# First expert layer of a fused network on Trainium2: features split 128 and 64, weights in parts of four blocks, loop written out, one weight table

## What was changed

A first-layer block is cut into a matmul over 128 features (`whole`) and one over 64 (`rest`). For even blocks the 128 are features 0 to 127 and the 64 stand on partitions 64 to 127; for odd blocks the 128 are features 64 to 191 and the 64 stand on partitions 0 to 63. The transposed tokens are kept in two overlapping views of 128 features. TensorE works in parts of four blocks, which run across the borders of chunks: four `whole` matmuls, four `rest` matmuls, then the second layer of the part before. PSUM of the first layer grows from two banks to four, two blocks to a bank, and the hidden buffers from three to eight; gelu waits for whole parts. Two chunks are transposed ahead instead of one. The two weight tables become one with 2502 floats a row, gathered by one indirect DMA. The loop over chunks is written out. The index table loses a column.

```diff
-            for at, n in ((2, GF), (3, w2_rows)):
-                link(nc.vector.tensor_scalar(table[:, :, at], ch_expert[:], float(n), part[:, 0:1], ALU.mult, ALU.add))
+            link(nc.vector.tensor_scalar(table[:, :, 2], ch_expert[:], 128.0, part[:, 0:1], ALU.mult, ALU.add))
...
-def ahead(i, s, n):
-
-    i, s = i + (s + n) // SL, (s + n) % SL
-    return None if isinstance(i, int) and SL * i + s >= NCHK else (i, s)
-
-
-def in_rounds(eng, step):
-
-    for s in range(SL):
-        step(0, s)
-    with eng.Fori(1, NCHK // SL - 1) as i:
-        for s in range(SL):
-            step(i, s)
-    for s in range(SL):
-        step(NCHK // SL - 1, s)
-
...
-        NR = 3
-        B1, B2 = M0 * D, M0 * D + M0
+        PART = 4
+        NPART = NCHK * M0 // PART
+        NR = 2 * PART
+        W2 = (M0 + M0 // 2) * 128
+        B1, B2 = W2 + M0 * D, W2 + M0 * D + M0
...
-        w1_rows, w2_rows = c["w1"], c["w2"]
-        at = [sb(f"at{s}", [128, 4], I32) for s in range(SL)]
+        at = [sb(f"at{s}", [128, 3], I32) for s in range(SL)]
         x = [[sb(f"x{s}{a}", [128, RW]) for a in range(2)] for s in range(SL)]
-        w1 = [sb(f"w1{s}", [GF, G * H0]) for s in range(SL)]
-        w2 = [sb(f"w2{s}", [128, B2 + D]) for s in range(SL)]
-        xt = [sb(f"xt{s}", [GF, G, PC]) for s in range(2)]
+        w = [sb(f"w{s}", [128, B2 + D]) for s in range(SL)]
+        xt = [sb(f"xt{s}", [128, 2, PC]) for s in range(2)]
         hid = [sb(f"hid{k}", [128, PC]) for k in range(NR)]
         one = sb("one", [128, 1])
...
-        p_h = ctx.enter_context(nc.psum_tensor("s0_p_h", [128, 2, 512], F32))
+        p_h = ctx.enter_context(nc.psum_tensor("s0_p_h", [128, 4, 512], F32))
         p_y = ctx.enter_context(nc.psum_tensor("s0_p_y", [128, 2, 512], F32))
-        p_xt = p_x[0:GF, 0:G * PC].rearrange("p (g t) -> p g t", g=G)
+        p_xt = p_x[:, 0:2 * PC].rearrange("p (v t) -> p v t", v=2)
...
+        def sums(ch, k):
+
+            n = M0 * ch + k
+            return p_h[:, n // PART % 2 * 2 + n % 2, n % PART // 2 * PC:(n % PART // 2 + 1) * PC]
+
+        def hidden(ch, k):
+
+            return hid[(M0 * ch + k) % NR]
...
+            def gather(ch):
+                s = ch % SL
                 pool.wait_ge(at_ready, ch + 1)
                 carry(0, ch)
                 for a in range(2):
                     nc.gpsimd.indirect_dma_start(x[s][a][:], None, rows[:, :],
                                                  bass.IndirectOffsetOnAxis(ap=at[s][:, a:a + 1], axis=0)
                                                  ).then_inc(x_in[s], 16)
-                nc.gpsimd.indirect_dma_start(w1[s][:], None, w1_rows[:, :],
-                                             bass.IndirectOffsetOnAxis(ap=at[s][0:GF, 2:3], axis=0)
-                                             ).then_inc(w1_in[s], 16)
-                nc.gpsimd.indirect_dma_start(w2[s][:], None, w2_rows[:, :],
-                                             bass.IndirectOffsetOnAxis(ap=at[s][:, 3:4], axis=0)
-                                             ).then_inc(w2_in[s], 16)
-
-            def step(i, s):
-                ch = SL * i + s
+                nc.gpsimd.indirect_dma_start(w[s][:], None, c["w"][:, :],
+                                             bass.IndirectOffsetOnAxis(ap=at[s][:, 2:3], axis=0)
+                                             ).then_inc(w_in[s], 16)
+
...
+            def indices(ch):
+                wait_reuse(dve, scattered, 32 * (ch - SL + 1))
+                nc.vector.tensor_copy(at[ch % SL][:], table[:, ch, :]).then_inc(at_ready, 1)
+
+            def copy_xt(ch):
+                if ch < NCHK:
+                    dve.wait_ge(turned, ch + 1)
+                    nc.vector.tensor_copy(xt[ch % 2][:], p_xt).then_inc(xt_copied, 1)
+
...
-                nxt = ahead(i, s, 1)
-                if nxt:
-                    copy_xt(*nxt)
+                copy_xt(ch + 2)
...
-            def step(i, s):
-                ch = SL * i + s
-                act.wait_ge(w2_in[s], 16 * i + 16)
+            for ch in range(NCHK):
+                s = ch % SL
+                act.wait_ge(w_in[s], 16 * (ch // SL) + 16)
                 for k in range(M0):
-                    act.wait_ge(first_done, M0 * ch + k + 1)
-                    wait_reuse(act, second_done, M0 * ch + k - NR + 1)
-                    nc.scalar.activation(hid[k % NR][:], p_h[:, k % 2, 0:PC], ACT.Gelu_apprx_tanh,
-                                         bias=w2[s][:, B1 + k:B1 + k + 1]).then_inc(gelu_done, 1)
-
-            in_rounds(act, step)
+                    n = M0 * ch + k
+                    act.wait_ge(first_done, n // PART + 1)
+                    wait_reuse(act, second_done, n - NR + 1)
+                    nc.scalar.activation(hidden(ch, k)[:], sums(ch, k), ACT.Gelu_apprx_tanh,
+                                         bias=w[s][:, B1 + k:B1 + k + 1]).then_inc(gelu_done, 1)
 
...
-            def turn(i, s):
-                pe.wait_ge(x_in[s], 32 * i + 32)
-                wait_reuse(pe, xt_copied, SL * i + s)
-                for a in range(2):
-                    for g in range(G):
-                        mm = nc.tensor.transpose(p_xt[:, g, a * 128:(a + 1) * 128], x[s][a][:, g * GF:(g + 1) * GF],
-                                                 t["ident"][:])
+            def turn(ch):
+                s = ch % SL
+                pe.wait_ge(x_in[s], 32 * (ch // SL) + 32)
+                wait_reuse(pe, xt_copied, ch)
+                for v in range(2):
+                    for a in range(2):
+                        mm = nc.tensor.transpose(p_xt[:, v, a * 128:(a + 1) * 128],
+                                                 x[s][a][:, v * 64:v * 64 + 128], t["ident"][:])
                 mm.then_inc(turned, 1)
 
-            def first(i, s, k):
-                ch = SL * i + s
-                if k == 0:
-                    pe.wait_ge(xt_copied, ch + 1)
-                    pe.wait_ge(w1_in[s], 16 * i + 16)
-                wait_reuse(pe, gelu_done, M0 * ch + k - 1)
-                for g in range(G):
-                    mm = nc.tensor.matmul(p_h[:, k % 2, 0:PC], w1[s][:, g * H0 + k * 128:g * H0 + (k + 1) * 128],
-                                          xt[s % 2][:, g, :], start=(g == 0), stop=(g == G - 1))
+            def blocks(q):
+
+                return [(n // M0, n % M0) for n in range(PART * q, PART * q + PART)]
+
+            def first(q):
+
+                wait_reuse(pe, gelu_done, PART * (q - 1))
+                for n, (ch, k) in enumerate(blocks(q)):
+                    if k == 0:
+                        pe.wait_ge(xt_copied, ch + 1)
+                        pe.wait_ge(w_in[ch % SL], 16 * (ch // SL) + 16)
+                    nc.tensor.matmul(sums(ch, k), w[ch % SL][:, k * 128:(k + 1) * 128], xt[ch % 2][:, k % 2, :],
+                                     start=(n < 2), stop=False, skip_group_check=True)
+                for ch, k in blocks(q):
+                    half = slice(64 - 64 * (k % 2), 128 - 64 * (k % 2))
+                    mm = nc.tensor.matmul(sums(ch, k), w[ch % SL][half, (M0 + k // 2) * 128:(M0 + k // 2 + 1) * 128],
+                                          xt[ch % 2][half, 1 - k % 2, :], start=False, stop=True,
+                                          skip_group_check=True)
                 mm.then_inc(first_done, 1)
 
-            def second(i, s, k):
-                ch = SL * i + s
-                if k == 0:
-                    pe.wait_ge(w2_in[s], 16 * i + 16)
-                    wait_reuse(pe, y_ready, ch - 1)
-                pe.wait_ge(gelu_done, M0 * ch + k + 1)
-                for a in range(2):
-                    mm = nc.tensor.matmul(p_y[:, s % 2, a * D:(a + 1) * D], hid[k % NR][:, a * 128:(a + 1) * 128],
-                                          w2[s][:, k * D:(k + 1) * D], start=(k == 0 and a == 0), stop=(k == M0 - 1),
-                                          skip_group_check=True)
-                mm.then_inc(second_done, 1)
-
-            def step(i, s):
-                nxt = ahead(i, s, 1)
-                for k in range(M0):
-                    if k + 1 < M0:
-                        first(i, s, k + 1)
-                    elif nxt:
-                        first(*nxt, 0)
-                    second(i, s, k)
-                    if k == 2 and nxt:
-                        turn(*nxt)
-
-            turn(0, 0)
-            first(0, 0, 0)
-            in_rounds(pe, step)
+            def second(q):
+                for ch, k in blocks(q):
+                    if k == 0:
+                        wait_reuse(pe, y_ready, ch - 1)
+                    pe.wait_ge(gelu_done, M0 * ch + k + 1)
+                    for a in range(2):
+                        mm = nc.tensor.matmul(p_y[:, ch % 2, a * D:(a + 1) * D],
+                                              hidden(ch, k)[:, a * 128:(a + 1) * 128],
+                                              w[ch % SL][:, W2 + k * D:W2 + (k + 1) * D],
```

(101 more changed lines are left out.)

## The program it belongs to

```
logits = xf @ gate_weight.T                                  # xf: layer norm of h, 5248 tokens x 192
scores = softmax(logits).T                                   # 8 experts x 5248 tokens
vals, idx = top_k(scores.reshape(-1), 2 * 5248)              # 10496 pairs of expert and token are kept
gate = zeros(E * S).at[idx].add(vals).reshape(E, S)
h   = gelu(einsum('sd,edh->esh', xf, w1) + b1, approximate)  # 192 -> 768 hidden
out = einsum('esh,ehd->esd', h, w2) + b2                     # 768 -> 192
y   = einsum('es,esd->sd', gate, out)                        # added to h
```

## Where the time went without the edit

| | before |
|---|---|
| median of 3 runs | 2450.56 us |
| lowest, highest | 2437.61, 2457.73 us |
| profiled execution: its time | 2454.76 us |
| profiled execution: its span | 2452.7 us |
| mean granted TensorE clock | 0.907 |
| PE, PEld busy | 85%, 70% |
| DVE, ACT, POOL busy | 52%, 32%, 39% |
| software DMA queue | 100.93 MB, 16.5% of 16 engines |

### Profiler output for the unedited kernel

The page is one execution under the profiler, slowest core; times in us unless marked ns, Lnnn a source line. Parts: engine busy times, 40 slices in busy tenths (PEclk is TensorE's granted clock), DMA queues, the critical chain, the costliest instruction groups (busy, mean ns, idle before and its releaser), DMA issues. The chain is left out here.

```text
span 2452.7 us, 61575 instructions
## 1 busy us (share of the span) xinstructions
PE 2082.8 (85%) x23048; PEld 1717.6 (70%) x23048; DVE 1273.1 (52%) x3166; ACT 789.1 (32%) x1997; POOL 959.3 (39%) x1374
## 2 busy tenths in 40 slices
PE   4699999999514899999967999999999973686993
PEld 3588888887313799999966887888888862244662
DVE  6367777777557122222214565566665557442444
ACT  0134444443200222222223443444444431113551
POOL 5123333332100777777742222222222211573444
PEclk9679999999655899999987999999999996788996
DMA  8200000000204777677731111101111113122335
GB/s 172 63 14 25 25 25 24 24 25 24 76 3 145 209 176 179 171 182 173 177 70 32 31 30 31 32 26 32 32 32 28 32 37 111 62 70 78 100 98 223
DMA packets 125694, 190.09 MB, mean 78 GB/s; under 512 B 20014, under 2 KB 104348, under 8 KB 124893
## 3 DMA queue, kind: packets, MB, share of 16 engines
q0 software_dynamic: 40512, 100.93, 16.5%
q1 hardware_dynamic: 83550, 86.98, 12.2%
q10 hardware_dynamic: 1536, 0.89, 0.1%
HBM read 137.55 MB, written 60.12 MB: 81 GB/s over the span
## 5 line engine op out<-in xcount | busy, mean ns | idle before, releaser
L2018 PE MATMUL s_p_h<-s_xt,s_w 96*128 96x256 f32 x1152 | 298.8, 381 | 2.7 <-DMA s_w<-in_f_w,s_at 2.7
L941 ACT ACTIVATE a_ex<-a_p_s,a_ntop 128x164 f32<-128x164 f32 (+1 forms) x512 | 168.6, 396 | 382.2 <-DVE a_ntop L864 382.2
L864 DVE TENSOR_REDUCE a_ntop<-a_p_s 128x3 f32<-128x492 f32 x192 | 116.6, 607 | 269.2 <-PE a_p_s L1033 217.6
L1995 ACT ACTIVATE s_hid<-s_p_h,s_w 128x256 f32<-128x256 f32 x288 | 136.5, 474 | 321.4 <-PE s_p_h L2018 321.3
L2029 PE MATMUL s_p_y<-s_w,s_hid 128*128 128x192 f32 x1152 | 236.1, 327 | 0.3 <-ACT s_hid L1995 0.3
L2018 PEld LDWEIGHTS s_p_h<-s_xt,s_w 96*128 96x128 f32 x1152 | 209.5, 191 | 19.5 <-issue 3.1
L2029 PEld LDWEIGHTS s_p_y<-s_w,s_hid 128*128 128x128 f32 x1152 | 204.3, 190 | 16.4 <-issue 1.0
L347 DVE TENSOR_TENSOR a_outer<-a_p_e,a_v0x 128x984 f32<-128x984 f32 x128 | 151.4, 1183 | 99.1 <-ACT a_v0x L432 62.8
L1023 PE MATMUL a_p_s<-a_qk,a_qh_a 128*32 128x164 f32 x2688 | 181.8, 309 | 4.1 <-issue 4.1
L1023 PE MATMUL a_p_s<-a_qk,a_qh_b 128*32 128x164 f32 x1344 | 180.5, 307 | 0.0
L1931 POOL DMA_INDIRECT h<-s_y,s_at x96 | 152.3, 1587 | 35.6 <-issue 35.0
(11 more groups left out here) (340 smaller groups left out, 4409.6 us busy)
## 6 DMA issues: line engine op xcount, KB each, us to landing
slots<-in_a_pad SPq DMA_DIRECT2D x32, 272.8 KB, 3.1
s_x<-slots SPq DMA_DIRECT2D x45, 194.0 KB
a_hb<-h SPq DMA_DIRECT2D x128, 63.0 KB
a_hres<-h SPq DMA_DIRECT2D x128, 63.0 KB
s_back<-picked SPq DMA_DIRECT2D x12, 576.0 KB, 8.4
f_h<-h SPq DMA_DIRECT2D x8, 768.0 KB, 10.3
rows<-f_rows SPq DMA_DIRECT2D x1, 4100.0 KB
h<-a_hnew SPq DMA_DIRECT2D x64, 63.0 KB
```

The source lines that it names most:

```text
L864: nc.vector.tensor_reduce(ntop[0:rows, QG * k:QG * k + n], p_s[0:rows, k % 2, 0:n * T].rearrange("p (i t) -> p i t", i=n), AX, ALU.max, ne ...
L941: a = nc.scalar.activation(ex[k % 3][0:rows, sl, :], p_s[0:rows, k % 2, sl * T:(sl + 1) * T], ACT.Exp, bias=ntop[0:rows, at:at + 1])
L1995: nc.scalar.activation(hid[k % NR][:], p_h[:, k % 2, 0:PC], ACT.Gelu_apprx_tanh, bias=w2[s][:, B1 + k:B1 + k + 1]).then_inc(gelu_done, 1)
L2018: mm = nc.tensor.matmul(p_h[:, k % 2, 0:PC], w1[s][:, g * H0 + k * 128:g * H0 + (k + 1) * 128], xt[s % 2][:, g, :], start=(g == 0), stop=( ...
```

## A guess before measuring

The prediction took the changed expert stage to be bound by TensorE: 47 to 62 us saved by overlapping 64-row matmuls, some 5 us back, net 50 us, giving 2400 us, range 2380 to 2431.

## Measured

Run time went up by 2.5%.

| | before | after |
|---|---|---|
| median of 10 runs | 2450.02 us | 2514.38 us |
| lowest, highest | 2437.12, 2472.09 us | 2497.6, 2521.9 us |
| ratio after / before, 95% interval | | 1.0249, 1.0207 to 1.0291 |
| profiled execution: its span | 2452.7 us | 2506.2 us |
| mean granted TensorE clock | 0.907 | 0.896 |

What follows compares the result with a forecast made beforehand.

Steps and rivals of the forecast that it cites:

- The stage is bound by TensorE, other engines don't count: First expert layer's 48 chunks, about 460 us: PE is always busy at clock 1.00, so only PE time counts.
- The loop written out costs nothing: Expert stage's loop over chunks: written out, it adds no time; chunks outside the loop already keep PE full.
- The 64-row matmuls on opposite halves overlap, three to four slots of 0.217 us saved in a part: First expert layer: eight half instructions take four or five slots, saving 0.65 to 0.87 us a part, 47 to 62 us.
- Changing row modes and the start cost some 5 us: Expert stage: the first chunk's wait for a larger transfer and two turns, plus row mode changes, give back some 5 us.
- Slower only if the halves don't overlap, 2455 us: First expert layer: 64-row matmuls don't overlap, 24 slots a chunk as before plus 5 us; chance of over 1% slower 0.04.
- net 50 of the forecast: Expert stage: 47 to 62 us saved by overlap over 72 parts, less some 5 us back, net 50 us.

## Looking back

### Why the prediction was wrong

The prediction was 2400 us, from 50 us saved in the changed stage and nothing changed elsewhere; the kernel took 2514.4 us instead of 2450.0. The main cause of the measured outcome is not in the changed stage. The change wrote a loop out and made TensorE's instruction stream ahead of attention 1 some 3,150 instructions longer (by a count; the queue that loads instructions carried 12 packets of 16.4 KB more, 66 against 54 in executions without stops). Attention 1's own loop, 1,634 instructions or 6.38 blocks of 256, was thereby moved. From then on TensorE loaded the loop anew at each of its 13 jumps back, nine packets each time. A pass of the loop took 51.5 us instead of 43.4: about 6.1 us of stop, and most of the rest because the granted clock stood at half for some 3.3 us of the matmuls behind it. Attention 1 went from 818.6 to 916.9 us, +98.2 by the unrounded times. That the loop's place decides this was shown from both sides. With 40 instructions added that compute nothing, the changed kernel took 2410.9 us, 1.3% faster than before (interval 0.6 to 2.0%), and attention 1 took 808.5 us. With 50 such instructions added, the kernel before took 2529.4 us, 3.7% slower (3.0 to 4.4%), and attention 1 took 914.0 us. With a whole block of 256 added, the changed kernel kept its 13 stops. That the loop stays loaded while it touches seven blocks, and is loaded anew when it touches eight, is inferred: it rests on a number of 30 to 32 uncounted instructions that was fitted to five placements, and it then foresaw two more, with 50 and with 40 instructions added.

Point by point:

- "The stage is bound by TensorE, other engines don't count." Right: PE stayed busy for all of the two stretches looked at, 40 and 100 us long, at a clock of 1.00.
- "The loop written out costs nothing." This is the step that failed: a term put at nothing that came to 98 us. It was argued from the chunks inside the stage, and there it holds: they ran without a stop. What it cost began over 100 us further on, in a loop that the change never touched.
- "The 64-row matmuls on opposite halves overlap, three to four slots of 0.217 us saved in a part." Right, and at the upper end. Windows of a tenth of a microsecond show two of them at once from the first moment (the line's own matmuls, in the kernel after):

```profile
1102.70:1102.80 0.10, 0.06 (x2) 0.06 (x2) 1.00 0.32 112
1102.80:1102.90 0.10, 0.10 (x2) 0.10 (x4) 1.00 0.28 96
```

  With all of them on the same half such windows showed one at a time, the eight instructions took 1.92 us instead of 1.07, and the stage was 65.6 us longer. That is a factor of 1.8 for two halves. The Trainium skill, "TensorE: Matmul & The Clock Gate", section "Part 3: Packing small matmuls — row/col tiling", states 3.07 for four row tiles of 32; no run here shows four, and the direction agrees.
- "Changing row modes and the start cost some 5 us." Mis-sized. Eight whole instructions take 1.82 us to the next group's start instead of 1.73, the 64-row ones 1.07 instead of 0.87, and the second layer 2.70 instead of 2.60: 0.39 us a part, 28 us over 72 parts. All of it lies at the two places where the rows change, from 128 to 64 and back, 0.19 us each: the matmul ahead of the change and the one behind it take about 0.1 us more than a slot, and the others a slot exactly. Weight loads show the same places, 0.33 us idle each time, as in this line of PEld after:

```profile
1102.74 0.73 PEld L2013 LDWEIGHTS s_p_h<-s_xt,s_w 64*128 64x128 f32 x8 [0.33 <-issue]
```

  So a part gained 0.87 - 0.39 = 0.48 us, 34.6 us over 72 parts, and 34.2 us is what the dispatch and expert stages show.
- "Slower only if the halves don't overlap, 2455 us." The wrong way to the other side was named. A hint stood in the profile: the one stop of 4.1 us with releaser "issue" ahead of the loop's score matmuls. It was a stop of the same kind, once; with the loop moved by 100 instructions it was gone and attention 1 took 813.2 us.

The forecast of 2400 us is near what the change gives once the loop stands well, 2409 and 2411 us in two placements. Part of that is luck and not the change's: in these placements attention 1 also lost the one stop that it had before. That stop was worth 8.6 us: in the kernel before, the score matmuls of attention 1 ran for 692.7 us from the first to the last (1309.6 to 2002.3), and with the loop moved by 100 instructions for 684.1 us (1318.7 to 2002.8). The changed stage itself gave 34 us and not the net 50 of the forecast.

The Trainium skill, "Runtime: NRT & Kernel Launch", section "Instruction fetch mechanics", states that TensorE's instruction memory is 128 KiB, refilled in blocks of 16 KiB or 256 instructions, and that a taken branch whose target isn't in the window forces a fetch of the target. The traces agree as to the size of a block (16.4 KB a packet) and as to a stop at such a branch (here 6.1 us). The same section speaks of a window of two blocks; here jumps back over seven blocks cost nothing in three placements, and the measurement decides.

What stays open: the 30 to 32 instructions that stand ahead of the counted ones were inferred from where stops came and went, and weren't seen. A pass with a stop loads nine packets, one more than the eight blocks that the loop is said to touch. The loop at its old place stopped once, at the third jump back of 13 and with eight packets, and not again; the count of blocks doesn't explain this, and it was not tried.

### What to carry to other kernels

A loop that nearly fills TensorE's instruction memory (here 6.38 blocks of 256 instructions, with stops in those placements in which, by the fitted count, it touches eight blocks) is at the mercy of every instruction added or removed ahead of it: look for "issue" idle time once a pass and for packets of the instruction queue inside the loop, before a slowdown is put down to the lines that were changed. When a change alters the length of the stream, compare stages and not only totals, and try it at a second placement before it is judged. Pairs of 64-row matmuls on opposite halves do run side by side, but each switch between 128 and 64 rows cost 0.19 us here, so the groups between switches should be long.

### What the runs showed of the hardware

- Two 64-row matmuls on opposite halves of the rows start within the same tenth of a microsecond (two in the first window, against one with all on the same half), and eight instructions take four slots (0.88 us) and not five: that a float32 matmul is two instructions holds nothing back.
- A change between 128 and 64 rows cost 0.19 us, 0.39 us for the two of a part. Changes between 96 and 128 rows in the kernel before cost next to nothing: its blocks took 1.52 us, and four slots of 0.216 with four of 0.162 are 1.51.
- A stop for instructions costs more than its own length. After 6.1 us idle the matmuls ran at half the granted clock (1.2 GHz) for some 3.3 us more; a pass lost 8.0 us in all. The half clock itself lasted 6.8 us, but its first half fell into the stop and cost nothing.
- The stop has a shape: with the loop beginning some 49 instructions before the end of a block (by the mended count) it came in two pieces, 3.57 and 1.97 us; with some 19 before it, in one of about 6.1 us. The pieces together were shorter, 5.2 us in the mean (67.7 us over 13 passes).
- Waits that are already met aren't free on TensorE. With 40, 50, 100, 130 and 256 instructions of two waits each, PE idled 10.30, 11.37, 16.73, 19.97 and 33.68 us ahead of the dispatch stage's first matmul: 0.11 us for each further instruction. Without them it idled 8.8 to 9.0 us there for a DMA, so that the first 25 or so are hidden (an estimate from these numbers).
